# Feed-forward outputs one group later, 14 weight parts measured in their buffers, and a new order of the first stage

## The edit

- `NEED`, the order of the feed-forward weights, has the two w2 parts of a group after the gates of the next group, and TensorE makes the outputs of group g-1 after the gates of group g. The product h is held in full rows in `works`, and is split into its halves one group later, in the step of the next group's w1; the last group uses other free buffers for its halves.
- The 14 last parts of w2 (70 to 83) leave the first stage. They are loaded into the buffers that the w2 halves have later, three at a time, behind the raw loads 5 to 9 in the feed-forward stage. GpSimd takes all 14 differences, ScalarE the 14 sums in steps 0 to 5. TensorE sums over the partitions within its seventh gate matrix, between the batches, and VectorE computes the w2 coefficient before step 6.
- Parts 42 to 69 all go through `part` and `big`; before, parts 72 to 83 went through `part` and `late`.
- The first stage's scheduler has new durations (VectorE, ScalarE, TensorE and GpSimd each with a factor of 1.10 to 1.14), a new model of DMA queue times, and new tuned priorities. So all engines' orders in the first stage differ.

```diff
-LATER = (42, 72)
+DIFFERENCE = {"DVE": ("DVE", 1.22, 1.22), "POOL": ("POOL", 2.35)}
+
+
+
+LATER, SOON = 42, 70
...
         if part == 0:
             after("measure", t - PARTS, 2)
-            if t >= LATER[1]:
-                after("weigh", T_UNIT[-1], 0)
-                after("row", TILES - 1, 0)
-            elif t >= LATER[0]:
+            if t >= LATER:
                 after("weigh", last_unit("T", len(GROUPS) // 2 - 1), 0)
...
-            after("measure", (GATING, UNITS)[t] - 1, 2)
+            after("measure", GATING - 1, 2)
...
-MEASURE_WEIGHT, PULL = 4.89, 0.00247
-FIRST = {"back": (-2.3, -2.4, -2.9, -2.9), "coef": (-14.3, 2.9), "ctx": (14.3,), "diag": (28.9, 31.7),
-         "early": (-27.2,), "fill": (1.4, 1.7, -1.1, -0), "finish": (-0.7, 0.1, -1.9, -5.7),
...
+MEASURE_WEIGHT, PULL = 3.413, 0.02268
...
+SLOW = {"PE": 1.107, "DVE": 1.101, "ACT": 1.135, "POOL": 1.135}
 
 NAMES = ("w1", "w3", "w2")
 GROUP = 2
-NEED = [(which, g + kk) for g in range(0, JT, GROUP) for kk, which in
-        ((0, "w1"), (0, "w3"), (1, "w1"), (1, "w3"), (0, "w2"), (1, "w2"))]
+
+
+NEED = [(which, g - back + kk) for g in range(0, JT + GROUP, GROUP) for kk, which, back in
+        ((0, "w1", 0), (0, "w3", 0), (1, "w1", 0), (1, "w3", 0), (0, "w2", GROUP), (1, "w2", GROUP)) if 0 <= g - back < JT]
+PLACE = {need: n for n, need in enumerate(NEED)}
+
+LOADED_AFTER, SUMMED_IN = {5: 3, 6: 3, 7: 3, 8: 3, 9: 2}, {0: 1, 1: 2, 2: 3, 3: 3, 4: 3, 5: 2}
+SUMMED = 6
...
+        held = [works[k] for k in range(GROUP)]
+        last_ht = [tuple(x[:, :, :].rearrange("p a b -> p (a b)") for x in w13[(2 * (JT - GROUP) + 1 + k) % W13])
+                   for k in range(GROUP)]
+
+        def split(j):
+
+            return last_ht[j % GROUP] if j >= JT - GROUP else tuple(x[:, :] for x in ht[j % GROUP])
+
+        def weight_of(j):
+
+            if j == JT - 1:
+                return tuple(x[:, :, :].rearrange("p a b -> p (a b)") for x in w13[(2 * JT - 1) % W13])
+            return tuple(x[:, :] for x in w2[j % W2])
...
+            if t >= SOON:
+                return tuple(late[:, (t - SOON) % W2, k, :] for k in range(2))
...
+            eng.wait_ge(me_abs, SOON)
+            eng.wait_ge(c_ok, 1)
...
             for n in range(EARLY, len(NEED)):
                 sp.wait_ge(f_lo, n - RAWS + 1)
                 load_raw(n)
+                for _ in range(LOADED_AFTER.get(n, 0)):
+                    if t == SOON:
+                        phase_one_over(sp)
+                    elif t >= SOON + W2:
+                        sp.wait_ge(me_abs, t - W2 + 1)
+                    which, j = divmod(t, JT)
+                    w, base = measured(t)
+                    sp.dma_start(w, d[NAMES[which]][j]).then_inc(ld_late[(t - SOON) % W2], 16)
+                    sp.dma_start(base, d["mean_" + NAMES[which]][j]).then_inc(ld_late[(t - SOON) % W2], 16)
+                    t += 1
...
+            def outputs(g):
+                pe.wait_ge(f_lo, PLACE["w2", GROUP * g + GROUP - 1] + 1)
+                for t in range(TILES):
+                    pe.wait_ge(g_hlo, (GROUP * g + GROUP - 1) * 2 + t // TPB + 1)
+                    for half in range(2):
+                        m = 2 * TILES * g + 2 * t + half
+                        if m >= 4:
+                            pe.wait_ge(o_acc, m - 3)
+                        elif m == 1:
+                            pe.wait_ge(g_silu, 4)
+                        elif m == LAST_COEF:
+                            pe.wait_ge(c_ok, 2)
+                        elif m:
+                            readers_through(pe, [had_last[m]])
+                        for kk in range(GROUP):
+                            j = GROUP * g + kk
+                            for n, (hh, ww) in enumerate(passes(split(j), weight_of(j))):
+                                a = pe.matmul(banks[m % 4], hh[:, t * P:(t + 1) * P],
+                                              ww[:, half * BANK:(half + 1) * BANK],
+                                              start=kk == 0 and n == 0, stop=kk == GROUP - 1 and n == 2)
+                        a.then_inc(o_mm, 1)
...
+                        if (u, b) == (SUMMED, 0):
+                            pe.wait_ge(c_sum, 2)
+                            readers_through(pe, [had_last[LAST_COEF]])
+                            pe.matmul(banks[LAST_COEF][:, 2:3], ones[:, :], csum[:, 2:3], start=True, stop=True).then_inc(c_mm, 1)
+                if g:
+                    outputs(g - 1)
+            outputs(JT // GROUP - 1)
...
+            def sum_up(t):
+
+                n, k = divmod(t, JT)
+                w = measured(t)[0]
+                if measurer(t) == "DVE":
+                    act.wait_ge(me_dve, measured_by("DVE", t))
+                else:
+                    act.wait_ge(me_pool, measured_by("POOL", t))
+                act.activation(w, w, ACT.Abs, accum_out=absum[:, n, k:k + 1]).then_inc(me_abs, 1)
...
+            def split_upper(j):
+
+                for b in range(BATCH):
+                    act.wait_ge(g_mul, 2 * j + b + 1)
+                    if j >= JT - GROUP:
+                        act.wait_ge(g_mm, gate_turn(2 * (JT - GROUP) + 1 + j % GROUP, 1))
+                    elif j >= GROUP and b == 0:
+                        act.wait_ge(o_mm, 2 * TILES * (j // GROUP))
+                    act.activation(split(j)[0][:, b * SEQ:(b + 1) * SEQ], held[j % GROUP][:, b * SEQ:(b + 1) * SEQ], ACT.Copy
+                                   ).then_inc(g_hhi, 1)
 
             phase_one_over(act)
-            for n in range(len(NEED)):
-                g, s = divmod(n, 6)
-                j, odd = GROUP * g + s // 2, s % 2
+            t = SOON
+            for n, (which, j) in enumerate(NEED):
                 if EARLY <= n + 2 < len(NEED):
                     upper(n + 2)
+                if which == "w1" and j >= GROUP:
+                    split_upper(j - GROUP)
+                elif which == "w2" and JT - 2 * GROUP <= j < JT - GROUP:
...
+                for _ in range(SUMMED_IN.get(n, 0)):
+                    sum_up(t)
+                    t += 1
...
+            def split_lower(j):
+
+                hi, lo = split(j)
+                for b in range(BATCH):
+                    cols = slice(b * SEQ, (b + 1) * SEQ)
+                    dve.wait_ge(g_hhi, 2 * j + b + 1)
+                    dve.tensor_tensor(lo[:, cols], held[j % GROUP][:, cols], hi[:, cols].bitcast(F32), ALU.subtract
+                                      ).then_inc(g_hlo, 1)
...
+                if n == SUMMED:
+                    sums(1)
+                    coefficients(1, banks[LAST_COEF])
+                    dve.wait_ge(c_ok, 2)
...
+                    if j >= GROUP:
+                        split_lower(j - GROUP)
...
+                        elif k == 3 and JT - 2 * GROUP <= j < JT - GROUP:
+                            split_lower(j + GROUP)
...
+            t = SOON
             for n in range(EARLY, len(NEED)):
                 difference(n)
+                for _ in range(LOADED_AFTER.get(n, 0)):
+                    pool.wait_ge(ld_late[(t - SOON) % W2], 32 * ((t - SOON) // W2 + 1))
+                    measure(t)
+                    t += 1
...
```

More of the change, by code:

```diff
@@ new lines @@
+    "mlp": [("PE", 1.89), ("ACT", 0.38), ("DVE", 0.42)],
+    "finish": [("PE", 5.32)] + RAT[1:8] + [("DVE", 3.55, 1.25)] + RAT[9:] + [("SP", 1.65), ("POOL", 0.73), ("DVE", 1.71),
+                                                                           ("POOL", 0.55), ("DVE", 0.16, 0.16)],
+    "measure": [("SP", 3.3), ("POOL", 2.35), ("ACT", 1.25)],
+    "x": [("SP", 1.65)],
+    "ctx": [("SP", 6.6)],
+    "diag": [("DVE", 3.84, 3.84)],
+    "raw": [("SP", 3.3), ("POOL", 2.35), ("ACT", 1.05)],
@@ L379, in phase_one_order @@
             if not missing:
-                weight[x] = engine_and_time(x)[1] + HOP + max([weight[y] for y in users[x]], default=0.0)
+                weight[x] = found_work(*x)[1] + HOP + max([weight[y] for y in users[x]], default=0.0)
                 todo.pop()
-    for n in range(UNITS):
+    for n in range(SOON):
         for part in range(3):
-            weight["measure", n, part] = MEASURE_WEIGHT * (UNITS - n)
+            weight["measure", n, part] = MEASURE_WEIGHT * (SOON - n)
     free_at = {"PE": 0.0, "DVE": 0.0, "ACT": 0.0, "POOL": 0.0, "SP": 40.0}
+    landed = free_at["SP"]
     done, order, banks, had, turned_had = {}, [], {}, {}, {}
@@ L467, in phase_one_order @@
             sets[n] = (stage, t)
-        free_at[engine] = start + us
+        free_at[engine] = start + (ISSUE if engine == "SP" else us - AHEAD_OF[engine])
         if way:
@@ L471, in phase_one_order @@
             shared = sorted(x for x in shared if x[1] > min(free_at["DVE"], free_at["POOL"]))
-        done[key] = start + us + (LANDING if engine == "SP" else 0.0)
+        done[key] = start + us
+        if engine == "SP":
+            done[key] = landed = max(start + LANDING, landed) + us
         ready.remove(key)
@@ new lines @@
```

(70 more changed lines are left out.)

159 lines of the change are left out of this document (63 added, 96 removed).

## The program it belongs to

```python
def _binary_diff_weight(w, base):
    d = w - base
    coeff = jnp.mean(jnp.abs(d))
    return base + coeff * jnp.sign(d)

x = x + _L0_xattn_ref(_layernorm(x), pos_BxS, ..., ctx_1024, ...)   # read, attention, write, read, MLP, write
# _L0_ffn_ref(_layernorm(x), w1, mean_w1, w2, mean_w2, w3, mean_w3), weights 3584 x 1024:
W1 = _binary_diff_weight(w1, mean_w1)
W2 = _binary_diff_weight(w2, mean_w2)
W3 = _binary_diff_weight(w3, mean_w3)
gate = jnp.einsum('bsh,ih->bsi', hidden_states, W1)
up = jnp.einsum('bsh,ih->bsi', hidden_states, W3)
h = jax.nn.silu(gate) * up
x = x + jnp.einsum('bsi,hi->bsh', h, W2)
```

## Baseline

| what | before |
|---|---|
| median of 3 runs | 1407.24 us (1401.03 to 1408.16) |
| the profiled execution: its time, its span | 1408.62 us, 1406.8 us |
| TensorE, VectorE, ScalarE, GpSimd busy over the span | 92%, 62%, 38%, 26% |
| first feed-forward matmul after the first stage (timeline) | starts at 490.03 us |
| chain that ended last, by engine | PE 72%, DVE 15%, issue 5%, ACT 5%, DMA 2% |
| its largest lines | PE pair L969 42% (gates), PE quad L1068 17% (outputs) |

### One profiled run, no edit

One profiled execution on the slowest core, in us unless ns is written; L12 is line 12 of the kernel. 1 busy time (PEld: TensorE's weight loads), 2 busy tenths in 40 slices (PEclk: granted clock), 3 DMA queues, 4 the chain that ended last, 5 costly groups with the idle time before them and its releaser, 6 DMA issues.

```text
span 1406.8 us, 16747 instructions
## 1 busy us (share of the span) xinstructions
PE 1292.9 (92%) x6548; PEld 1015.8 (72%) x6548; DVE 868.6 (62%) x1135; ACT 530.1 (38%) x809; POOL 361.9 (26%) x197
## 2 busy tenths in 40 slices
PE   4887788877887899999999999999999999999998
PEld 4754555545665678888888888888788888888887
DVE  6768777778878865546564546363645546554544
ACT  4776665855655432222222222222222222222220
POOL 2222333233234422222222222222222222222210
PEclk9998988987899899999999999999999999999999
DMA  8476887577731222322222222232222232222312
GB/s 339 147 273 252 287 285 267 208 288 274 268 132 31 105 90 93 105 102 90 90 94 97 109 90 90 90 106 102 91 90 90 95 111 94 90 90 90 116 34 120
DMA packets 53826, 197.55 MB, mean 140 GB/s; under 512 B 6626, under 2 KB 6900, under 8 KB 53236
## 3 DMA queue, kind: packets, MB, share of 16 engines
q1 hardware_dynamic: 53748, 196.49, 38.7%
HBM read 192.27 MB, written 4.19 MB: 140 GB/s over the span
## 4 chain that ended last, share of the span: by engine, by line
PE 72%; DVE 15%; issue 5%; ACT 5%; DMA 2%; POOL 1%; SPq 0%; DVEq 0%; ACTq 0%
PE pair L969 42%; PE quad L1068 17%; PE pair L952 2%; DVE negwide L1372 2%; PE quad L915 1%; DMA ctxw<-in_mean_w 1%; DVE raw_w L1448 1%; DVE hid L1438 1%; PE pair L1022 1%; PE quad L905 1%; PE pair L843 1%; ACT prob L1122 1%; PE pair L824 1%; DVE wr_q L1425 1%; DVE big L1547 1%
## 5 line engine op out<-in xcount | busy, mean ns | idle before, releaser
L1633 POOL TENSOR_TENSOR raw_w<-raw_w,raw_base 128x1024 f32<-128x1024 f32 x84 | 215.5, 2567 | 661.5 <-DMA raw_base<-in_mean_w 661.5
L969 PE MATMUL pair<-xnT_hi,w_hi 128*128 128x512 f32 x880 | 343.8, 391 | 3.3 <-DVE xnT_lo L1557 3.3
L969 PE MATMUL pair<-xnT_lo,w_hi 128*128 128x512 f32 x880 | 343.6, 390 | 0.0
L969 PE MATMUL pair<-xnT_hi,w_lo 128*128 128x512 f32 x880 | 343.5, 390 | 0.0
L1590 DVE TENSOR_TENSOR hf<-sgf,pair 128x512 f32<-128x512 f32 x56 | 38.5, 688 | 282.1 <-PE pair L969 282.1
L1182 ACT ACTIVATE w_hi<-raw_w 128x1024 fp32r<-128x1024 f32 x84 | 88.8, 1058 | 324.0 <-DVE raw_w L1448 323.8
L969 PEld LDWEIGHTS pair<-xnT_hi,w_hi 128*128 128x128 f32 x880 | 166.1, 189 | 38.6 <-issue 2.7
L969 PEld LDWEIGHTS pair<-xnT_lo,w_hi 128*128 128x128 f32 x880 | 165.9, 189 | 34.5
L969 PEld LDWEIGHTS pair<-xnT_hi,w_lo 128*128 128x128 f32 x880 | 165.9, 189 | 34.4
L1068 PE MATMUL quad<-w_hi,h_hi 128*128 128x512 f32 x448 | 175.4, 391 | 9.3 <-DVE hid L1570 9.3
L1448 DVE SCALAR_TENSOR_TENSOR raw_w<-raw_w,coeff,raw_base 128x1024 f32<-128x1024 f32 x84 | 166.8, 1988 | 19.9 <-ACT raw_w L1165 19.9
(11 more groups left out here) (234 smaller groups left out, 1561.4 us busy)
## 6 DMA issues: line engine op xcount, KB each, us to landing
raw_w<-in_w SPq DMA_DIRECT2D x84, 512.0 KB, 3.8
raw_base<-in_mean_w SPq DMA_DIRECT2D x84, 512.0 KB, 4.6
part<-in_w SPq DMA_DIRECT2D x28, 512.0 KB, 4.1
part<-in_mean_w SPq DMA_DIRECT2D x28, 512.0 KB, 5.3
ctxw<-in_w SPq DMA_DIRECT2D x28, 512.0 KB, 4.8
ctxw<-in_mean_w SPq DMA_DIRECT2D x28, 512.0 KB, 6.3
big<-in_w SPq DMA_DIRECT2D x20, 512.0 KB, 3.8
big<-in_mean_w SPq DMA_DIRECT2D x20, 512.0 KB, 4.8
```

The costliest lines, as they stand in the source:

```text
L969: a = pe.matmul(banks[gate_bank(u, b)], ww[:, k, :], xx[:, k, :], start=k == 0 and n == 0, stop=k == KF - 1 and n == 2)
L1633: pool.tensor_tensor(w[:, :], w[:, :], base[:, :], ALU.subtract).then_inc(f_diff, 1)
```

## On the chip

The kernel needs nearly the same time, 0.37% less.

The changed kernel takes 1399.49 us in the median of 20 runs (1392.11 to 1414.23), the kernel before 1403.70 us in the same number (1401.03 to 1408.16). The ratio is 0.9963, with a 95% interval of 0.9946 to 0.9981; all ratios here are taken over the fast runs alone (without the two of the changed kernel at 1413.9 and 1414.2 us) and can differ from the quotient of the two medians, 0.9970 here. The profiled executions are 13.5 us apart (spans 1393.3 and 1406.8 us), three times the difference of the medians: the one of the changed kernel was among its fastest, and the one of before took 1408.6 us, more than any of the 20.

A forecast was written before the change was run, and what follows sets the result against it. The prediction took TensorE, 99% busy, to bound the feed-forward stage and no single engine to bound the first stage; its terms summed as 1407 - 17 - 5 + 7 = 1392 us, with a range of 1377 to 1405 us.

The forecast's parts named there:

- 17 us off the first stage: First stage: 14 parts' work leaving and the new order together shorten it by 17 us.
- 11 us for the work that leaves it: First stage: removed subtractions, sums and 14.7 MB of loads let attention and MLP work move ahead, 11 us less.
- 6 us for a better order: First stage: the scheduler's new order, resting on better durations, takes 6 us off.
- 5 us for the later outputs: Feed-forward stage: later outputs remove most of TensorE's 9.3 us wait for the accumulation at each group, 5 us less.
- 7 us for a wait at the w2 sum: Feed-forward stage: TensorE waits about 7 us at the w2 sum, as 18.9 MB of loads must come first.
- The rival: New order packs no better, GpSimd and loads run late, TensorE waits some 20 us: about 1416 us; slower given 0.09.

## Review

### Why the gain was forecast too large

**The measured outcome.** The change gives 4.2 us in the first 20 runs (1403.7 to 1399.5 us, ratio 0.9963 with an interval of 0.9946 to 0.9981), where 15 us were forecast (1407 to 1392 us). In a second set of 12 runs it gives nothing that can be told from noise (1404.9 us beside 1404.0 us, ratio 0.9980, interval 0.9952 to 1.0008). The main cause is that the first stage ends hardly earlier, though the measuring of 14 weight parts left it. Its end is taken where VectorE finishes the last lower half of the feed-forward input. The median span less the profiled feed-forward stage puts it at 1397.7 - 911.5 = 486.2 us with the change and at 1401.9 - 914.2 = 487.7 us before (a launch takes 1.8 us more than its span); in the second set it was 1403.1 - 912.4 = 490.7 us, against 488.0 us of before beside it. The feed-forward stage behind it was 10.0 us shorter with the late work left out (914.2 to 904.2 us), and the late work took 7.3 us of that back (904.2 to 911.5 us).

**The step that failed: 17 us off the first stage, 11 us for the work that leaves it and 6 us for a better order.** With the old order untouched and the same 14 parts left out of it, neither loaded nor subtracted nor summed, the kernel took 1399.2 us against 1404.0 us: the work was worth about 5 us, not 11 (6.5 us by the ratio, with an interval of 2.5 to 10.2 us). The busy time of one engine was taken as if it were time on the path. In that kernel's execution VectorE was busy for 17 us less up to the end of the stage (379.3 to 362.3 us), and the stage ended 9 us earlier (492.6 to 483.6 us); the rest became idle time. The last part was measured 65 us earlier, and what was left was the attention and MLP work: VectorE's two largest waits, for a matrix product and for a ScalarE result of that work, were 19.1 and 15.0 us before and 18.9 and 18.9 us then. The other 6 us, for the new order, had no row behind them, and the runs show a loss in their place. By the same subtraction the old order with the 14 parts left out ends at about 482 us (1397.4 - 915.5), and the new one at 486 to 492 us in the five kernels that have it (the change, its second set, and the change with the late work left out, half moved to VectorE, or not loaded). With the new order TensorE is also at the low clock when the last gates start, in all five: with the late work left out the first 48 of them took 13.4 us where they took 11.2 us before. The forecast had no term for that. As an estimate from these pieces, which no run shows, the old order with the 14 parts left out, together with the later outputs and the late work, would take 482 + 901 + 7 + 2 = 1392 us.

**What the order is worth.** That better durations make a better order couldn't be read from the profile. The scheduler's old tables with 70 parts gave 1429.4 us, and the new tables with all 84 parts 1477.9 us, with the first stage's end at 523.8 and 568.7 us. The tables are tuned to one set of work. Changing the set without them costs 25 to 74 us against the kernel before, five times and more what the set itself is worth.

**Right in kind, far too small: 5 us for the later outputs.** All of TensorE's waits on the accumulation are gone, 9.3 us in 12 waits. What the later outputs give is read best from two kernels that have them, measure all 84 parts in the first stage and have no low clock at the start of the gates. Reduced to the same number of matmuls, their feed-forward stage takes 901.0 us in both, 13 us less than the 914.2 us before. The mechanism was the one forecast, the split of h no longer stands just before a group's outputs, but the term took only half of the waits. The other 4 us are busy time: 3960 matmuls took 901.1 us before and would take 897 us at the mean of those kernels (an estimate); why isn't shown.

**Right in size, partly by luck: 7 us for a wait at the w2 sum.** The wait is 5.0 us (5.5 us in the second execution), and with the late work left out the stage takes 904.2 us in place of 911.5 us, 7.3 us less. The other 2 us go with the clock: behind the wait TensorE ran at 1.2 GHz for part of the window from 540 to 560 us (granted clock 0.83; 1.00 without the late work). The forecast laid the wait on the loads, 18.9 MB at 291 GB/s. They ran at 388 GB/s from 500 to 520 us, and with 11 of the 14 late parts not loaded the wait was still 4.3 us. GpSimd holds it: it takes 14 late differences of 2.88 us (the median) and four raw ones ahead of the sum, and from 499 to 542 us it had no pause over 0.6 us. With half of the late ones on VectorE the wait was 1.7 us, and then GpSimd waited for loads. The Trainium skill, "SBUF — State Buffer", section "Who interferes with whom", says that a VectorE instruction with two inputs in SBUF contends with a GpSimd instruction that reads SBUF. The trace fits that: a late difference at 482.3 us took 2.37 us with no VectorE instruction beside it for its first 1.2 us, and the slowest, at 524.2 us, took 3.38 us with a VectorE subtraction of two SBUF tiles running from 524.0 to 525.3 us.

**The sum and the range.** The terms came out, in the first set, at about 1 us more for the first stage in place of 17 us less (its end 1.5 us earlier, and 2 us of low clock), 13 us less for the later outputs in place of 5, and 7 us more for the late work as forecast. So 1377 to 1405 us held the time because two errors partly cancelled, 18 us one way and 8 us the other. The rival, a new order that packs no better, was named as the way to a slower kernel. Its first half came true, its wait of some 20 us didn't (5.0 us), and since the later outputs gave more than forecast, the kernel isn't slower.

### What to carry to other kernels

- In a stage where the two busiest engines are 77 to 80% busy and none bounds it, take removed work for a part of its busy time, not for all of it. Here 11 us of VectorE, 15 us of ScalarE and 14.7 MB of loads gave 5 us. Price such work by leaving it out with the order held fixed.
- A change of the work together with a list scheduler's tuned tables is one change. Neither half can be priced by trying it alone: the kernels with one half were 25 and 74 us slower than the kernel before.
- Before two stages are compared from a common mark, count the matmuls behind it. The same feed-forward program took 907.6 and 910.3 us behind two first stages, with 3989 and 4001 matmuls; reduced to 3960 both took 901.0 us.
- Work moved into the gaps of a saturated stage has a deadline there. Count it on the slowest engine that it uses (here GpSimd, 14 x 2.88 us) as well as in bytes: here GpSimd's count was the longer one, and once half of it was on VectorE the loads were next.

### What the runs showed that was not expected

The same first-stage program ended at 481.8, 496.4, 491.6, 492.8 and 482.9 us in five executions, while the stage behind it repeated within 1 us (911.5 and 912.4 us in two executions of the same kernel). Over 20 runs of the change the time goes from 1392 to 1414 us, and the mean granted clock is 0.969 in the fastest and 0.951 in the slowest. The kernel before went from 1401 to 1408 us in the first set and from 1392.5 to 1414.3 us in 35 runs of a later one, so this spread isn't the change's alone. In the first stage TensorE pauses often, and the granted clock changes between its two levels (1.2 and 2.4 GHz). When the last gates start, TensorE has just waited 2.2 and 2.4 us with one group of eight matmuls between; the first 24 of them took 7.98 us in the change's execution, where 24 at full clock take 5.44 us. The chain of waits shows both, first the changed kernel, then the kernel before:

```profile
481.83 7.98 PE pair L1009 x24
```
```profile
503.83 5.44 PE quad L969 x24
```

The Trainium skill, "TensorE: Matmul & The Clock Gate", section "What's actually happening", says that the number of matmuls at the low clock differs from run to run of one kernel. The traces agree: the same 24 gates took 7.28 us in the second execution of the changed kernel. A single pair of profiles gave three times the difference of the medians here, and two sets of runs gave 4.2 us less and 0.9 us more, so a gain of this size needs many runs. What makes the first stage of one program end at different times is open.
